# A pairwise-attention tower: the index addition on GpSimd, and a new order for scores, early sums and pooled sets on TensorE

### What does this kernel compute?

```python
# e: (512, 33, 128), one row of each of 33 tables per sample
row, col = np.triu_indices(33, k=1)                 # 528 pairs
inner  = e[:, row] * e[:, col]                      # (512, 528, 128)
fm     = relu(einsum('bpd,ad->bpa', inner, attn_W) + attn_b)
scores = einsum('ba,bpa->bp', gnn_feature, fm)
attn   = softmax(scores, axis=1)
pooled = einsum('bp,bpd->bd', attn, inner) * 100.0
z = concatenate([gnn_feature, pooled], axis=1)
h = concatenate([z, gnn_feature], axis=1)
h = maximum(h @ W_top1 + b_top1, 0.0)
h = maximum(h @ W_top2 + b_top2, 0.0)
y = h @ W_top3
```

### Which lines change?

Where the indices are added, and where scores, sets and early sums stand.

GpSimd adds the first rows of the tables to the indices, where VectorE did. TensorE computes scores 9 and 10 behind unit (11, 2), where they stood behind (12, 1). Behind unit (14, 0) scores 11 to 13 now come ahead of pooled set 0, and not behind it. The matmul that spreads the early sums moves from behind unit (12, 1) to the place between unit (14, 1) and set 1, and writes to the end of another PSUM bank, which set 0 has used; it waits until VectorE has read set 0. VectorE inverts these sums in its tail behind the first half of `fm` of step 14, where it did so ahead of the products of step 14; in the tail the maximum of the MIDDLE stage goes ahead of weighing set 0.

```diff
-SET_AHEAD_OF_SCORES, SET_BEHIND_SCORES = {(14, 0): 0, (15, 0): 2}, {(14, 1): 1}
-SCORES_AT = {(4, 1): (0, 1, 2), (7, 1): (3, 4, 5), (10, 1): (6, 7, 8), (12, 1): (9, 10),
+SET_AHEAD_OF_SCORES, SET_BEHIND_SCORES = {(15, 0): 2}, {(14, 0): 0, (14, 1): 1}
+SCORES_AT = {(4, 1): (0, 1, 2), (7, 1): (3, 4, 5), (10, 1): (6, 7, 8), (11, 2): (9, 10),
              (14, 0): (11, 12, 13), (15, 0): (14,)}
+SUMS_WITH_SET = 1
...
+        def sums_ps(g):
+            m0, m1 = steps_summed(g)
+            n = QUADS * (m1 - m0)
+            return s_ps[:, BANKF - n:BANKF] if g == 0 else scores_ps(SUMMED[g][1])[:, QUADS * m0:QUADS * m1]
...
+            pool.wait_ge(ids_loaded, 16)
+            pool.tensor_tensor(idx[:, :], idx_in[:, 0, :], idx_in[:, 1, :], ALU.add).then_inc(idx_ready, 1)
             pool.wait_ge(idx_ready, 1)
...
-                pe.matmul(scores_ps(last)[:, at], ones[:, :], own_sums[:, at], start=True, stop=True).then_inc(sums_done, 1)
+                pe.matmul(sums_ps(g), ones[:, :], own_sums[:, at], start=True, stop=True).then_inc(sums_done, 1)
...
                 if k == EARLY_SETS:
                     pe.wait_ge(rel_by_vector, 1)
-                elif k == 0 or k > EARLY_SETS:
-                    pe.wait_ge(inv_ready, 1 if k == 0 else 2)
+                elif k > EARLY_SETS:
+                    pe.wait_ge(inv_ready, 2)
+                elif k == 0:
+                    pe.wait_ge(max_ready, SIDES * (EARLY + 1))
+                    pe.wait_ge(exp_done, EXPS[EARLY])
                 else:
                     pe.wait_ge(pool_read, k)
+                if k == SUMS_WITH_SET + 1:
+                    pe.wait_ge(inv_ready, 1)
...
                     if (n, u) in SET_BEHIND_SCORES:
+                        if SET_BEHIND_SCORES[n, u] == SUMS_WITH_SET:
+                            pe.wait_ge(pool_read, SUMS_WITH_SET)
+                            spread_sums(0)
                         pool_set(SET_BEHIND_SCORES[n, u])
-                    if n == EARLY_FOLD_AT - 1 and u == 1:
-                        spread_sums(0)
...
-                dve.reciprocal(inv_sum[:, at], scores_ps(SUMMED[g][1])[:, at]).then_inc(inv_ready, 1)
+                dve.reciprocal(inv_sum[:, at], sums_ps(g)).then_inc(inv_ready, 1)
...
-            dve.wait_ge(ids_loaded, 16)
-            dve.tensor_tensor(idx[:, :], idx_in[:, 0, :], idx_in[:, 1, :], ALU.add).then_inc(idx_ready, 1)
...
             for n in range(2, STEPS):
-                if n == EARLY_FOLD_AT + 1:
-                    invert_sums(0)
                 products(n)
...
+            row_max(MIDDLE)
             pool_weigh(0)
-            row_max(MIDDLE)
             pool_sum(0)
-            pool_weigh(1)
             fold(MIDDLE)
+            pool_weigh(SUMS_WITH_SET)
+            add_parts(STAGES[LATE][0], (0,))
+            invert_sums(0)
             pool_sum(1)
-            add_parts(STAGES[LATE][0], (0,))
             add_parts(STAGES[LATE][0], (1,))
```

### What does the profiler show before the change?

The page is one execution under the profiler, slowest core; times in us unless marked ns, Lnnn a source line. Parts: engine busy times, 40 slices in busy tenths (PEclk is TensorE's granted clock), DMA queues, the critical chain, the costliest instruction groups (busy, mean ns, idle before and its releaser), DMA issues.

```text
span 94.7 us, 1980 instructions; the slowest of 8 cores (92.9 to 94.7 us)
## 1 busy us (share of the span) xinstructions
PE 88.3 (93%) x786; PEld 55.3 (58%) x786; DVE 80.8 (85%) x133; ACT 58.7 (62%) x96; POOL 38.5 (41%) x31
## 2 busy tenths in 40 slices
PE   3988969899999999999999999899999999999981
PEld 3974525465655666556666556456655655465870
DVE  0759399999999999999999789999997768979921
ACT  6003198688993898866889938993882682830020
POOL 2588425898896297994576500050000000000000
PEclk9999999999999999999999999999999999999999
DMA  0211101000101010010000059221510030200000
GB/s 13 38 42 42 54 2 28 7 28 28 54 2 29 5 31 0 28 35 28 9 23 28 0 190 385 83 69 27 41 29 0 0 50 12 27 5 2 7 0 0
DMA packets 4328, 3.50 MB, mean 37 GB/s; under 512 B 2812, under 2 KB 3580, under 8 KB 4320
## 3 DMA queue, kind: packets, MB, share of 16 engines
q1 hardware_dynamic: 3712, 2.20, 10.0%
q0 software_dynamic: 608, 1.18, 4.5%
HBM read 3.01 MB, written 0.35 MB: 36 GB/s over the span
## 4 chain that ended last, share of the span: by engine, by line
PE 76%; DVE 13%; issue 4%; ACT 2%; another core or an unknown queue 2%; POOL 1%; POOLq 0%; DVEq 0%; ACTq 0%
PE banks L356 52%; PE banks L393 8%; DVE inner L644 7%; PE banks L472 5%; PE banks L447 4%; PE banks L430 2%; DVE last_pooled L735 2%; ACT attn_lines L598 1%; PE banks L387 1%; PE banks L501 1%; PE banks L534 1%; ACT rel L585 1%; PE banks L466 1%; DVE attn_un L723 1%
## 5 line engine op out<-in xcount | busy, mean ns | idle before, releaser
L356 PE MATMUL banks<-inner,params 128*64 128x264 f32 x512 | 60.4, 389 | 1.1 <-DVE inner L644 0.7
L585 ACT ACTIVATE rel<-banks,shift,size 128x528 f32<-128x528 f32 x60 | 47.0, 791 | 14.8 <-PE banks L356 11.2
L356 PEld LDWEIGHTS banks<-inner,params 128*64 128x64 f32 x512 | 35.4, 137 | 23.1 <-issue 2.5
L644 DVE TENSOR_TENSOR inner<-e_t 128x1056 f32<-128x1056 f32 (+1 forms) x36 | 39.1, 1130 | 1.0 <-ACT e_t L563 0.9
L314 POOL DMA_INDIRECT rows<-in_table,idx x16 | 27.3, 1706 | 13.2 <-ACT rel L585 11.5
L661 DVE SCALAR_TENSOR_TENSOR fm<-rel,turn_sign 128x528 f32<-128x528 f32 x30 | 23.8, 833 | 0.9 <-ACT rel L585 0.9
L393 PE MATMUL banks<-fm,diag 128*32 128x264 f32 x120 | 7.9, 391 | 0.1
L472 PE MATMUL banks<-ident 128*128 128x128 f32 x30 | 6.4, 386 | 1.5 <-POOL ident L309 1.5
L472 PEld LDWEIGHTS banks<-ident 128*128 128x128 f32 x30 | 5.8, 289 | 1.9 <-POOL ident L309 1.5
L598 ACT ACTIVATE attn_lines<-banks,neg_max 64x264 f32<-64x264 f32 x6 | 3.1, 512 | 4.1 <-DVE neg_max L681 4.0
L393 PEld LDWEIGHTS banks<-fm,diag 128*32 128x32 f32 x120 | 3.3, 109 | 3.0 <-issue 1.2
(11 more groups left out here) (69 smaller groups left out, 46.1 us busy)
## 6 DMA issues: line engine op xcount, KB each, us to landing
w<-in_W_top SPq DMA_DIRECT2D x1, 768.0 KB, 6.4
w<-in_W_top SPq DMA_DIRECT2D x1, 512.0 KB, 7.3
rows<-in_table,idx POOLq DMA_INDIRECT x16, 3.3
band_scratch<-attn_lines SPq DMA_DIRECT2D x2, 110.2 KB
band<-band_scratch SPq DMA_DIRECT2D x4, 37.1 KB, 3.0
head<-in_head_rows SPq DMA_DIRECT2D x1, 128.0 KB, 8.1
band_scratch<-attn_lines SPq DMA_DIRECT2D x2, 61.2 KB
params<-in_attn_params SPq DMA_DIRECT2D x1, 98.0 KB, 3.2
```

The lines of the kernel that those rows point to most:

```text
L356: mm = pe.matmul(x_ps[HALF_P * j:HALF_P * (j + 1), at % X_GROUPS, h, 0:HALF], attn_w_t[:, HALF_P * p:HALF_P * (p + 1)], inner[:, n % SLOTS ...
L585: act.activation(rel[:, n % SLOTS, a, p, :, :], x_ps[:, at % X_GROUPS, :, 0:HALF], ACT.Relu, bias=shift[:, p, c:c + 1], scale=size[:, p, c ...
L644: dve.tensor_tensor(inner[:, n % SLOTS, h, q0:q0 + nq, :].rearrange("p q (i k) -> p q i k", k=HALF_HOPS), flat(e_t[:, :, :], at, [[ROWS * ...
```

### What were the times without the change?

| | |
|---|---|
| time, median of 3 runs (lowest to highest) | 96.41 us (95.92 to 96.44) |
| the profiled execution's own time | 96.52 us |
| its span in the trace, slowest core (all cores) | 94.7 us (92.9 to 94.7) |
| TensorE matmul busy | 88.3 us, 93% of the span |
| VectorE busy | 80.8 us, 85% |
| ScalarE busy | 58.7 us, 62% |
| GpSimd busy | 38.5 us, 41% |
| share of TensorE in the chain that ended last | 76% |
| share of VectorE in that chain | 13% |
| granted TensorE clock, slowest core | 1.0 |

### What happened to the run time?

The kernel now needs 1.1% more time.

| | before | after |
|---|---|---|
| median of 24 executions | 96.14 us | 97.17 us |
| ratio to before (95% interval) | | 1.0112 (1.0084 to 1.0141) |
| span of the slowest core in the trace | 94.7 us | 95.3 us |
| cores above 94.6 us in that trace | core 1 | cores 1, 2, 3 |
| the other cores | 92.9 to 93.7 us | 93.5 to 94.1 us |

The change makes the kernel 1.1% slower. The times lie on two levels: of 23 executions of before, 11 took 95.35 to 95.92 us and 12 took 96.04 to 96.58; of 19 after, one took 95.91 and 18 took 96.91 to 97.31. So two things differ, the levels themselves and how often the upper one is met.

A forecast was written before the change was run, and what follows sets the result against it. TensorE's matmuls were taken to bound the kernel from about 18 to 82 us. The terms summed to +0.34 us, perhaps 0.1 less from the rest, for a forecast of 96.65 us, range 95.95 to 97.1.

The forecast's parts named there:

- 0.41 us of idle time: Ahead of unit (12, 0) TensorE waits 0.41 us for ScalarE's relu; scores 9 and 10 behind (11, 2) fill it.
- pay the early sums on top: The early sums still have to come after set 0, 0.34 us later on.
- not 0.38: VectorE's list loses only the reciprocal, 0.38 us, so the last `fm` comes at 71.80 instead of 72.18 us.
- a third of the three scores' 1.48: Behind unit (14, 0) scores 11 and 12 take two thirds of 1.48 us, score 13 the remaining 0.49.
- not 0.75: Scores 11 and 12 end at 71.05 us; TensorE waits 0.75 us for the last `fm` ahead of score 13.
- The premise: TensorE's matmuls bound the kernel from about 18 to 82 us; VectorE's list is unbroken before the last `fm`.
- "Nothing" for the index addition: At the first gather, 3.08 us in, GpSimd's addition replaces a handover of similar length; counted as nothing.
- The way named to the other side: If the `fm` additions' slowdown at 62.04 us (2.31 against 1.45) shrinks, the stall stays filled: about 95.9 us.

### Why the prediction missed

**Main cause.** The kernel got 1.03 us slower at the median (96.14 to 97.17), and two costs make that up. The new order of scores, sums and sets costs 0.60 us on every core: from VectorE's first `fm` addition to its last copy, which leaves out the start, a core took 75.2 to 75.5 us before and 75.8 to 76.1 after, and with the order alone, the index addition back on VectorE, still 75.7 to 76.1. The other 0.4 us come from the start. On some cores ScalarE and VectorE are held up until about 11.9 us by results of TensorE that its records show done by about 10 us; such a core ends 1.0 to 1.8 us behind the others, and the slowest core is the time. The times before lie on two levels 0.94 us apart (medians 95.49 and 96.43). By these levels 18 of 19 executions after had a held core and 12 of 23 before, which makes 0.4 us by estimate.

**The order: direction right, size off, and the wrong engine as the bound.** The prediction had TensorE fill its 0.41 us of idle time, run into score 13 before VectorE had the last `fm`, and pay the early sums on top, +0.34 us in all less perhaps 0.1; 0.60 was measured. Filling the idle time did happen, and so did the wait. The terms that were mis-sized: `fm` came 0.27 us earlier than before, not 0.38; score 13 by itself took 0.66 us, not a third of the three scores' 1.48; and the start of score 13 was 71.96 us instead of 71.80. TensorE waited 1.14 us there, not 0.75, because it also arrived 0.2 us sooner; that part cost nothing, as VectorE set the moment. The premise was that TensorE's matmuls bound the kernel here and that VectorE's list is unbroken. In truth VectorE's inversion of the early sums waited for TensorE's sums before the change, about 1 us of it visible as a gap on three cores and hidden on the others by a slowed instruction. The new order took that wait away, but GpSimd's addition of two weight blocks then slowed one VectorE instruction by 1.0 to 1.1 us on every core, so hardly any of the gain arrived. With that addition moved behind the middle softmax `fm` came 1.1 us earlier and the time behind the start fell by 1.1 us, so VectorE's chain is shown to be the bound. With score 13 moved behind the pooled set, which then fills the wait, only 0.3 us came back: the early sums then wait 0.49 us for the weighing of that set, a second hook in the new order.

**"Nothing" for the index addition: the step that failed.** The prediction compared the addition's length on the two engines and the first gather's start, and there it was right (3.08 us before and after on core 1). It did not ask what the engine that lost the addition would do with the time. VectorE cleared a tile 1.9 us earlier, the second gather lost its neighbour (1.33 to 0.97 us on core 1), and TensorE began to turn the rows of the fourth gather 0.3 us earlier there (9.92 to 9.62 us). With that early clearing a core was held in 38 of 39 executions of four kernels, and with the late one in 37 of 60 of two. With the addition alone moved to GpSimd the time shows little of it, at a ratio to before of 1.0028 (0.9983 to 1.0073), as before had a held core in 11 of 14 executions on that chip. That the moment of the gathers is the link is shown by a filler ahead of the third gather, which delayed it by 0.33 us: only two of ten executions then had a core held in full and three in part, where ten of ten had one on the same chip with the gathers undelayed and GpSimd's weight addition moved behind the middle softmax. Why a core is held stays open. Because of this term the time left the range, whose upper end of 97.1 us would have held the order's cost alone (96.14 + 0.60).

**The starting point** was 96.41 us, the median of three executions of which two were on the upper level; over 24 the median is 96.14. That error of 0.27 us made the forecast of 96.65 look closer to 97.17 than its sum of the change, +0.24 against 1.03, was.

**The way named to the other side** was the slowdown of two `fm` additions on VectorE (2.31 us against 1.45), worth -0.5 us if it shrank. It did not: after the change GpSimd's addition slowed a VectorE instruction on all eight cores. With that addition moved away the time behind the start was 0.5 us under that of before, the size the prediction gave; the whole time did not fall (96.12 us, ratio to before 1.0004), as every execution had a held core.

### What carries over to other kernels?

When an operation leaves an engine, write down what that engine will now start earlier and what runs beside it then; here a gather that came 0.3 us sooner cost more than it brought. When work is moved ahead to fill a wait, check the producer of the next thing in line: here TensorE's gain ended at VectorE's last `fm`, and the pooled set had been standing there to cover that wait. Look also at what a third engine does beside the one that sets the end: moving the weight addition on GpSimd to a later place gave back 1.1 us behind the start.

### What did the runs show of the hardware?

GpSimd's addition of two blocks in SBUF (1.3 to 2.7 us in the records) made one VectorE instruction beside it about 0.9 to 1.1 us longer: a 64x16 copy took 1.25 instead of 0.16 us, two `fm` additions 2.46 instead of 1.43, one product 2.34 instead of 1.25. On three cores of before no VectorE instruction was longer, and the addition itself took 2.5 to 2.7 us. The Trainium skill, "SBUF — State Buffer", section "Who interferes with whom", says that VectorE and GpSimd share a pair of ports as an exclusive lock: a VectorE instruction with two SBUF inputs contends with a GpSimd instruction that reads SBUF, and a copy can when it runs in a two-port mode. These rows agree in which instructions suffer, though no run shows in which mode the copies ran, and the run with the addition moved agrees in the size.

A memset by VectorE beside the preparation of an indirect DMA on GpSimd stretched it: the second gather took 1.29 to 1.44 us on 15 of the 24 core traces with the late memset and 0.97 to 0.98 on the other nine, for which no run here shows the reason; with the early memset it took 0.97 to 0.99 on all 40.

The held cores were not expected. In each of the eight traces (before, after, six experiments) that has any, they lie on one die, and it is the one whose traces lack many semaphore increments of the first 12 us: of the 16 that the fourth gather makes 0 to 7 are recorded there, and all 16 on the other die. Where TensorE began to transpose that gather's rows by 9.80 us on that die, the core was held, 7 of 7; from 9.88 to 10.07 us four of ten were, and four more in part; from 10.12 us on none of 15. On the other die none of 32 was, though some began at 9.62 us. What holds them is not settled. That it comes from the recording of events is only argued: the Trainium skill, "NOTIFIC — the notification-queue block", section "7.1 Overflow: three behaviours, one of which stalls the engine", says that the block's internal pipeline pushes back rather than lose a record, and that a stall count other than zero would mean that this path had throttled an engine. No run here reads that count.
